# Tables on the middle partitions, pair 0 in two halves, and stores from one queue

## What was changed

- `x` of pair 0 is loaded in two halves of 512 columns, each with a semaphore of its own.
- W's table moves from partitions 0 to 63 to partitions 32 to 95. DVE picks each pair by four instructions on 32 partitions, where there were two on 64, and the picks stand elsewhere in its order.
- A's table moves from quadrants 0 and 2 to quadrants 1 and 2; SP issues its first part, and ACT its second, once B has landed.
- PE runs four idle matmuls between turn_x(0) and mix(0); sum_bx(2) moves behind add_low_rank(0), and in the quads 1 and 2 the second half of the next sum_bx moves behind add_low_rank.
- SP issues all stores, apart from the high halves of the last two pairs, which ACT issues.

The loops over `coming` in the diff are empty here: with four transposed pairs, `range(PAIR * (q + 1), min(PAIR * (q + 2), 4))` has no element for q of 1 or more.

```diff
@@ -19,7 +19,7 @@
 ROWS = P // QUAD
-IDLE = 31
+IDLE = (31, 4)
 TURNED = 8
@@ -41,8 +41,9 @@
     quadrant = [slice(j * ROWS, (j + 1) * ROWS) for j in range(QUAD)]
+    middle = slice(ROWS, ROWS + C)
     PART = BANK // 2
-    a_home = [(quadrant[0], slice(0, PART)), (quadrant[2], slice(PART, BANK))]
     with ExitStack() as ctx:
         def sb(name, shape, dt=F32):
@@ -61,7 +62,7 @@
         ids = sb("ids", [1, 2, batches], I32)
         a_table = sb("a_table", [P, adapters, PART])
         b_table = sb("b_table", [P, adapters, K, R])
-        w_table = sb("w_table", [C, mixes, C])
+        w_table = sb("w_table", [P, mixes, C])
         idle_rows = sb("idle_rows", [P, P], mybir.dt.bfloat16)
         unread = sb("unread", [1, 1])
@@ -91,6 +92,7 @@
         parity_ready = sem("parity_ready")
         idle_ready = sem("idle_ready")
         a_loaded, b_loaded, w_loaded = sem("a_loaded"), sem("b_loaded"), sem("w_loaded")
+        x_first = [sem(f"x_first{h}") for h in range(H)]
         x_loaded = [sem(f"x_loaded{p}") for p in range(pairs)]
         xt_loaded = [sem(f"xt_loaded{p}") for p in range(turned_pairs, pairs)]
         a_picked, b_picked, w_picked = sem("a_picked"), sem("b_picked"), sem("w_picked")
@@ -120,6 +122,12 @@
             to = out[PAIR * p:PAIR * (p + 1), :, h * BANK:(h + 1) * BANK].rearrange("b c t -> c b t")
             return eng.dma_start(to, y[rows_of[h], PAIR * p:PAIR * (p + 1), :])
+        def load_a(eng, part):
+            eng.dma_start(a_table[quadrant[1 + part]],
+                          a_rows[:, :, :, part * PART:(part + 1) * PART].rearrange("r h a t -> (r h) a t")
+                          ).then_inc(a_loaded, 16)
         @block.sync
         def _(sp):
             def load(p):
@@ -131,13 +139,14 @@
                 sp.dma_start(x_t_direct[:, p - turned_pairs].rearrange("t (h n) c -> t h n c", h=H), x_turned[:, at]
                              ).then_inc(xt_loaded[p - turned_pairs], 16)
-            load(0)
-            sp.dma_start(w_table[:], w_rows).then_inc(w_loaded, 16)
+            for h in range(H):
+                cols = slice(h * BANK, (h + 1) * BANK)
+                sp.dma_start(x_pair[:, 0, cols], x[0:PAIR, :, cols].rearrange("b c t -> (b c) t")
+                             ).then_inc(x_first[h], 16)
+            sp.dma_start(w_table[middle], w_rows).then_inc(w_loaded, 16)
             sp.dma_start(b_table[:], b_cols).then_inc(b_loaded, 16)
             load(1)
-            for home, cols in a_home:
-                sp.dma_start(a_table[home], a_rows[:, :, :, cols].rearrange("r h a t -> (r h) a t")
-                             ).then_inc(a_loaded, 16)
+            load_a(sp, 0)
             for p in range(2, pairs):
                 if p >= turned_pairs:
                     load_turned(p)
@@ -146,6 +155,8 @@
                 sp.wait_ge(y_by_act, p + 1)
                 sp.wait_ge(y_by_dve, p + 1)
                 store(sp, p, 0).then_inc(stored_low, 16)
+                if p < pairs - PAIR:
+                    store(sp, p, 1).then_inc(stored_high, 16)
             sp.wait_ge(stored_low, 16 * pairs)
             sp.wait_ge(stored_high, 16 * pairs)
@@ -162,15 +173,14 @@
                                         ALU.max, ALU.min).then_inc(ids_ready, 1)
             pool.wait_ge(ids_ready, 2)
             adapter_of = loaded_ids(pool, 0, adapters)
-            pool.wait_ge(a_loaded, 16 * len(a_home))
-            for q in range(quads):
-                for j in range(QUAD):
-                    for home, cols in a_home:
-                        last = nc.gpsimd.tensor_copy(
-                            a_sel[quadrant[j], q, cols].rearrange("k (n t) -> k n t", n=1),
-                            a_table[home, bass.ds(adapter_of[QUAD * q + j], 1), :])
-                last.then_inc(a_picked, 1)
+            pool.wait_ge(a_loaded, 32)
+            for j in range(batches):
+                for part in range(2):
+                    last = nc.gpsimd.tensor_copy(
+                        a_sel[quadrant[j % QUAD], j // QUAD, part * PART:(part + 1) * PART].rearrange("q (n t) -> q n t", n=1),
+                        a_table[quadrant[1 + part], bass.ds(adapter_of[j], 1), :])
+                if j % QUAD == QUAD - 1:
+                    last.then_inc(a_picked, 1)
         @block.scalar
         def _(act):
@@ -204,6 +214,7 @@
             adapter_of = loaded_ids(act, 0, adapters)
             copy_xt(0)
             act.wait_ge(b_loaded, 16)
+            load_a(act, 1)
             pick_b(0)
             pick_b(1)
             copy_xt(1)
@@ -214,13 +225,17 @@
             copy_xt(3)
             pick_b(5)
             for q in range(quads):
+                if q >= 1:
+                    for p in range(PAIR * (q + 1), min(PAIR * (q + 2), turned_pairs)):
+                        copy_xt(p)
                 copy_y(q, 0)
                 copy_y(q, 2)
-                store_high(2 * q)
                 if q == 0:
                     pick_b(6)
                     pick_b(7)
-                store_high(2 * q + 1)
+                if q == quads - 1:
+                    store_high(2 * q)
+                    store_high(2 * q + 1)
         @block.vector
         def _(dve):
@@ -237,10 +252,11 @@
             def pick_w(p):
                 for b in range(PAIR):
-                    last = nc.vector.tensor_tensor(
-                        w_mix[rows_of[b], p, :].rearrange("q (n d) -> q n d", n=1),
-                        w_table[:, bass.ds(mix_of[PAIR * p + b], 1), :],
-                        identity[0:C, 0:C].rearrange("q (n d) -> q n d", n=1), ALU.add)
+                    for part in range(C // ROWS):
+                        last = nc.vector.tensor_tensor(
+                            w_mix[quadrant[PAIR * b + part], p, :].rearrange("q (n d) -> q n d", n=1),
+                            w_table[quadrant[1 + part], bass.ds(mix_of[PAIR * p + b], 1), :],
+                            identity[quadrant[1 + part], middle].rearrange("q (n d) -> q n d", n=1), ALU.add)
                 last.then_inc(w_picked, 1)
             def copy_xt(p):
@@ -268,18 +284,19 @@
                 dve.wait_ge(out_summed, q + 1)
                 nc.vector.tensor_copy(y[:, QUAD * q + j, :], ps_out[:, j, :]).then_inc(y_by_dve, 1)
-            copy_xt(0)
             dve.wait_ge(w_loaded, 16)
             pick_w(0)
+            copy_xt(0)
             pick_w(1)
+            pick_w(2)
             copy_xt(1)
-            pick_w(2)
             pick_w(3)
             copy_bxt(0)
             copy_bx(0)
             copy_xt(2)
             dve.wait_ge(parity_ready, 1)
             copy_v(0)
+            pick_w(4)
             copy_y(0, 1)
             copy_y(0, 3)
             copy_xt(3)
@@ -288,10 +305,16 @@
                 if q > 1:
                     copy_y(q - 1, 3)
                 copy_bx(q)
+                coming = range(PAIR * (q + 1), min(PAIR * (q + 2), turned_pairs))
+                if len(coming):
+                    copy_xt(coming[0])
                 copy_v(q)
+                if len(coming) > 1:
+                    copy_xt(coming[1])
                 if q + 1 < quads:
-                    pick_w(PAIR * (q + 1))
-                    pick_w(PAIR * (q + 1) + 1)
+                    pick_w(PAIR * q + 3)
+                if q + 2 < quads:
+                    pick_w(PAIR * q + 4)
                 copy_y(q, 1)
             copy_y(quads - 1, 3)
@@ -299,7 +322,7 @@
         def _(pe):
             def turn_x(p, h):
-                pe.wait_ge(x_loaded[p], 16)
+                pe.wait_ge(x_loaded[p] if p else x_first[h], 16)
                 if p >= 1:
                     pe.wait_ge(xt_copied[h], p)
                 for n in range(KH):
@@ -308,14 +331,15 @@
                                                identity[:])
                 last.then_inc(xt_turned[h], 1)
-            def sum_bx(p):
-                if p >= turned_pairs:
-                    pe.wait_ge(xt_loaded[p - turned_pairs], 16)
-                pe.wait_ge(b_picked, p + 1)
-                if p % PAIR == 0 and p >= PAIR:
-                    pe.wait_ge(bxt_copied, p // PAIR)
-                for k in range(K):
+            def sum_bx(p, chunks=range(K)):
+                if chunks[0] == 0:
+                    if p >= turned_pairs:
+                        pe.wait_ge(xt_loaded[p - turned_pairs], 16)
+                    pe.wait_ge(b_picked, p + 1)
+                    if p % PAIR == 0 and p >= PAIR:
+                        pe.wait_ge(bxt_copied, p // PAIR)
+                for k in chunks:
                     if p < turned_pairs and k % KH == 0:
                         pe.wait_ge(xt_copied[k // KH], p + 1)
                     chunk = x_t[:, p, k, :] if p < turned_pairs else x_t_direct[:, p - turned_pairs, k, :]
@@ -323,7 +347,8 @@
                     rows = slice(g * BR, (g + 1) * BR)
                     last = nc.tensor.matmul(ps_bx[rows, p % PAIR, :], b_pair[:, p, k, :, :].rearrange("q b r -> q (b r)"),
```

(32 more changed lines are left out.)

## What the kernel has to compute

```python
# x (128, 64, 1024); A (8, 1024, 16); B (8, 16, 1024); W (16, 64, 64); all float32
Bx  = einsum('bni,bri->bnr', x, B[adapter_ids])
x1  = x + einsum('bnr,bor->bno', Bx, A[adapter_ids])
out = x1 + einsum('bct,bcd->bdt', x1, W[mix_ids])
```

## Where the time went without the edit

| | before |
|---|---|
| time, median of 3 runs | 47.7 us (47.54 to 48.42) |
| profiled execution, its own time | 47.87 us |
| its span, slowest core (core 1) | 46.0 us (cores: 43.8 to 46.0) |
| busy in the span: PE, DVE, POOL, ACT | 31.2, 17.0, 13.8, 11.5 us |
| chain that ended last: PE, DVE, DMA | 52%, 13%, 12% |
| HBM read, written | 7.60 MB, 4.19 MB |
| on core 4, the chain's wait for x of pair 1 | 2.43 to 11.17 us |

### One profiled run, no edit

One profiled execution on the slowest core, in us unless ns is written; L12 is line 12 of the kernel. 1 busy time (PEld: TensorE's weight loads), 2 busy tenths in 40 slices (PEclk: granted clock), 3 DMA queues, 4 the chain that ended last, 5 costly groups with the idle time before them and its releaser, 6 DMA issues.

```text
span 46.0 us, 1034 instructions; the slowest of 8 cores (43.8 to 46.0 us)
## 1 busy us (share of the span) xinstructions
PE 31.2 (68%) x367; PEld 16.3 (35%) x367; DVE 17.0 (37%) x44; ACT 11.5 (25%) x30; POOL 13.8 (30%) x40
## 2 busy tenths in 40 slices
PE   1998039359999959995599994999969964000000
PEld 1996039020592647631333632336324220000000
DVE  0600000560006956329522599425592224600000
ACT  0930003540009170637700017000170004400000
POOL 3240000000006989889889883000000000000000
PEclk9999999999999999999999999999999999975555
DMA  0199999899999999699999999999954998269960
GB/s 0 25 264 335 157 196 388 291 192 233 189 264 410 406 410 314 125 214 267 388 392 371 340 395 399 394 322 328 264 192 103 182 290 294 80 144 212 274 257 25
DMA packets 4808, 11.87 MB, mean 258 GB/s; under 512 B 514, under 2 KB 1026, under 8 KB 4802
## 3 DMA queue, kind: packets, MB, share of 16 engines
q1 hardware_dynamic: 3648, 9.70, 72.3%
q10 hardware_dynamic: 1154, 2.10, 14.7%
HBM read 7.60 MB, written 4.19 MB: 256 GB/s over the span
## 4 chain that ended last, share of the span: by engine, by line
PE 52%; DVE 13%; DMA 12%; issue 3%; ACT 2%; DVEq 2%
PE ps_out L359 18%; DMA x_pair<-x 12%; PE ps_out L368 10%; PE ps_xt L307 10%; PE ps_bx L324 7%; DVE y L269 6%; PE ps_sv L336 5%; DVE w_mix L240 4%; ACT y L196 2%; PE ps_sv L345 2%; DVE x_t L249 2%; DVEq L47 1%; DVE bx_t L254 1%; DVEq L240 1%; DVE v L263 1%
## 5 line engine op out<-in xcount | busy, mean ns | idle before, releaser
L170 POOL COPY a_sel<-a_table 32x256 f32 x32 | 12.6, 393 | 12.1 <-DMA a_table<-a_rows 10.7
L359 PE MATMUL ps_out<-x_pair,w_mix 64*64 64x512 f32 x64 | 9.6, 672 | 2.2 <-DVE w_mix L240 1.2
L196 ACT COPY y<-ps_out 128x512 f32<-128x512 f32 x8 | 4.3, 589 | 14.2 <-PE ps_out L368 14.2
L307 PE MATMUL ps_xt<-identity,x_pair 128*128 128x128 f32 x32 | 6.0, 334 | 2.1 <-DMA x_pair<-x 2.1
L269 DVE COPY y<-ps_out 128x512 f32<-128x512 f32 x8 | 5.3, 686 | 3.5 <-PE ps_out L368 3.4
L249 DVE COPY x_t<-ps_xt 128x512 f32<-128x512 f32 x4 | 2.8, 688 | 10.4 <-PE ps_xt L307 10.4
L307 PEld LDWEIGHTS ps_xt<-identity,x_pair 128*128 128x128 f32 x32 | 4.6, 175 | 3.8 <-issue 3.7
L191 ACT COPY x_t<-ps_xt 128x512 f32<-128x512 f32 x4 | 2.3, 586 | 11.6 <-PE ps_xt L307 11.6
L240 DVE TENSOR_TENSOR w_mix<-w_table,identity 64x64 f32<-64x64 f32 x16 | 4.8, 298 | 0.2
L368 PE MATMUL ps_out<-a_sel,v 32*64 32x512 f32 x64 | 4.5, 613 | 0.4 <-DVE v L263 0.4
L375 PE MATMUL ps_bx<-idle_rows 128*128 128x128 bf16 x31 | 3.5, 310 | 1.0 <-DVE idle_rows L227 1.0
(11 more groups left out here) (16 smaller groups left out, 8.4 us busy)
## 6 DMA issues: line engine op xcount, KB each, us to landing
x_pair<-x SPq DMA_DIRECT2D x8, 512.0 KB, 12.1
x_t_direct<-x_turned SPq DMA_DIRECT2D x4, 512.0 KB, 17.1
out<-y SPq DMA_DIRECT2D x8, 256.0 KB, 5.3
out<-y ACTq DMA_DIRECT2D x8, 256.0 KB, 5.5
b_table<-b_cols SPq DMA_DIRECT2D x1, 512.0 KB, 6.9
a_table<-a_rows SPq DMA_DIRECT2D x2, 256.0 KB, 9.7
w_table<-w_rows SPq DMA_DIRECT2D x1, 256.0 KB, 6.5
ids_raw<-ids_rows ACTq DMA_DIRECT2D x1, 0.1 KB
```

Of the source, the lines that this page charges most:

```text
L170: last = nc.gpsimd.tensor_copy(a_sel[quadrant[j], q, cols].rearrange("k (n t) -> k n t", n=1), a_table[home, bass.ds(adapter_of[QUAD * q + ...
L196: nc.scalar.copy(y[:, QUAD * q + j, :], ps_out[:, j, :]).then_inc(y_by_act, 1)
L307: last = nc.tensor.transpose(ps_xt[:, h, n * P:(n + 1) * P], x_pair[:, p, k * P:(k + 1) * P], identity[:])
L359: nc.tensor.matmul(ps_out[rows_of[h], PAIR * i + b, :], w_mix[rows_of[b], p, :], x_pair[rows_of[b], p, h * BANK:(h + 1) * BANK], start=Tru ...
```

## Measured

New time over old: 1.175, so slower.

The change made the kernel slower: 56.33 us (median of 4 runs, 55.60 to 57.19) against 48.06 us (47.54 to 48.96), a ratio of 1.175 with a 95% interval of 1.141 to 1.209. Some executions show a lower clock on one die: ratios and intervals are of the others alone, medians and ranges of all.

A forecast was written before the change was run, and what follows sets the result against it. It took the kernel as bound first by PE's first operands, then by the chain mix, fold, v, low-rank term, copies of y. 47.7 - 2.3 + 1.3 - 0.6 = 46.1, taken as 46.3 us, range 45.2 to 47.5.

The forecast's parts named there:

- A's two parts must have landed by about 13.5: Condition for add_low_rank(0) at about 17.0 us in the slowest core; A's second part competing with x loads moved 46.1 to 46.3.
- The way to the other side: A's second part lands at about 16, GpSimd's first eight copies end near 19.5, doubled picks paid in full: 48.2 us.
- The gain of 2.3 us at the start: Slowest core's add_low_rank(0) starts at about 17.0 us instead of 19.30, as all cores are drawn to the least delayed one.
- pair 0 in halves: First transposes start earlier; with w_mix picked before the x_t copy, mix(0) starts at about 8.8 us instead of 9.72.
- the idle matmuls: Four before mix(0) shorten PE's pause; mix(0) was put to end at 10.3 us instead of 11.70.
- The doubled picks: On VectorE after copy_v(1), eight picks take about 3.3 us beside GpSimd ahead of copy_y(1, 1), giving back 1.3 us.
- The half of sum_bx behind add_low_rank: In two later rounds, half of a sum_bx moved behind add_low_rank returns 0.6 us.
- The stores: Moving them frees ScalarE, which isn't on the chain; the tail stays unchanged.

## Afterwards

### Why the prediction was wrong

**The main cause.** The kernel is slower because ScalarE issues the second half of A's table only once B has landed. With that alone put into the kernel before, the time went from 48.9 to 57.3 us; the whole change gives 56.3 against 48.1. With SyncE issuing both halves in the changed kernel, it fell to 52.6. In the change the half is issued at 8.7 to 10.8 us and takes 9.3 to 11.4 us to land. SyncE has by then queued almost all of x, and the profile shows the DMA engines 98% busy or more. GpSimd, which waits for both halves, starts to pick A at 19.2 to 21.9 us instead of 13.5 to 14.7. The first add_low_rank, which had begun at 17.3 to 19.2 us, begins at 22.7 to 25.4, and everything behind it moves with it. By the medians of the cores this is 5.6 us, and the half clock after PE's pause adds 0.9. The second cost is that W is picked by twice as many instructions: 1.5 us of the 8.3 by which the median core grew.

**The step that failed first: "A's two parts must have landed by about 13.5".** The prediction named this as a condition of its gain and then nearly treated it as given, at a price of 0.2 us. The second part landed at 19.0 to 21.7 us. The rows to size it were there: in the slowest core of the kernel before, each half of A took 9.1 to 10.3 us from issue to landing, though issued at about 3 us. Added to the moment at which B landed there (8.7 us), that gives 18 to 19 us, not 13.5. The slack was small too: GpSimd's first quad takes 3.5 us, so it was ready at about 17.6 us for a matmul at 19.2.

**The way to the other side was the right mechanism with too small a size.** It said that a late second part of A would hold up GpSimd and add_low_rank, and put the landing at 16 us and the time at 48.2. The landing came at 21.2 us in the slowest core. Behind PE's pause of 4.8 us the granted clock was 1.2 GHz too, and the next sixteen matmuls took 0.95 us longer; the prediction had no term for that.

**The gain of 2.3 us at the start did not exist.** The forecast was that pair 0 in halves would bring mix(0) forward to 8.8 us in the slowest core and the first add_low_rank from 19.3 to 17.0. With A issued by SyncE again and W picked by two instructions a pair, all the steps meant for the start remain, and the kernel took 48.1 us beside 48.5 for the kernel before; add_low_rank began at 17.2 to 20.2 us. The sum had been built on the one core in which mix(0) began at 9.72 us. In the other seven it began at 7.1 to 8.5 us already, and what bound them next was x of pair 1: its transposes began at 9.9 to 11.4 us, and in the kernel with the two costs undone at 11.1 to 13.0. The transposes of pair 0 did begin sooner, at 4.2 to 4.4 us in the change where they had begun at 4.3 to 6.6. But mix(0) also needs W, which VectorE could pick only from 6.8 to 8.0 us on in the change, when it had landed, and mix(0) began at 7.8 to 9.0 us. In the slowest core that was 8.82, as forecast, but its eight matmuls took 1.98 us as before and ended at 10.8, not at 10.3: the idle matmuls did not shorten PE's pause ahead of it, which was 3.0 us there and 1.2 before. PE's wait for x of pair 1 stood in the figures of the kernel before, where it was the longest piece of core 4's chain (8.74 us), but not in the sum.

**The doubled picks: right where they were priced, not complete.** Four instructions for a pair instead of two were to cost 1.3 us ahead of the copy of y after v(1); the picks there took 2.96 us in the slowest core after the change where they had taken 1.66. But put alone into the kernel before they cost 3.7 us (52.2 against 48.5), since they stand in front of a copy in three places and lengthen PE's pauses. In the whole change most of that stayed hidden behind the wait for A. A pick of 32 partitions took 218 ns in the median and one of 64 took 220, so halving the rows doubled the work. The Trainium skill's page "VectorE: DVE Perf Modes", section "The TRN2 errata — SBUF-src ops pay a fixed extra latency per instruction", gives a VectorE instruction a fixed cost and one per element along a partition; the trace agrees, as both forms have 64 elements there.

**The half of sum_bx behind add_low_rank was to return 0.6 us.** It returned about 0.2, as the two rounds are 0.1 us shorter each. With the two costs undone, a round from mix(4) to mix(6) takes 5.42 us where it took 5.50, for two reasons. Ahead of it, add_low_rank begins 3.36 us after mix(4) instead of 3.51, although half a sum_bx (0.29 us) is gone, since it now waits for the copy of v. Behind it, the longer sum_bx ends as late as the copy of y for which mix waited before, and 0.06 us is lost again.

**The stores** were to leave the tail unchanged, and did: from the last copy of y to the end of the span it is 6.7 us before and after.

### What to carry to other kernels

A load that waits for another load's landing before it is issued pays a whole flight a second time, here about 10 us for 256 KB. Before moving an issue, add the flight time that the trace shows to the new moment of issue, and compare with when its reader's result is needed. When several cores run the same program, build the sum on what bounds most of them: a gain in the one core that is late for a reason of its own ends at the next arrival that binds the others. And splitting a short vector instruction in two by partitions doubled its cost here, as each half took as long as the whole (218 and 220 ns).

### What was not expected of the hardware

- Issued at about the same moment (10.4 and 11.7 us), 256 KB needed 10.8 us on ScalarE's queue and 21.8 us at the end of SyncE's. A second queue passes a backlog, but is far from free of it.
- Issued at the start on ScalarE's queue, the same 256 KB took 5.1 to 10.6 us, and B's flight grew from 6.9 to 8.3 us in the median, against the same kernel with both parts from SyncE. Why three cores needed about 10 us and the others 5 to 7 stays open.
- Eight picks of w_mix beside GpSimd's copies took 3.41 us, or 0.43 each, against about 0.23 each alone. Copies from PSUM kept their time (686 ns for y's, before and after).
- In the change, PE's pause before mix(4) was 1.5 to 2.0 us. In one core it was followed, 1.6 us after its end, by half clock for a mix (1.98 instead of 1.09 us), and in seven it was not. With both parts of A from SyncE, three of eight cores showed it after pauses of 1.7 to 2.2 us.
